# Where the transfers of x and the residuals stand in one DMA queue, and how x is totaled

**Trace summary.** One profiled execution on the slowest core, in us unless ns is written; L12 is line 12 of the kernel. 1 busy time (PEld: TensorE's weight loads), 2 busy tenths in 40 slices (PEclk: granted clock), 3 DMA queues, 4 the chain that ended last, 5 costly groups with the idle time before them and its releaser, 6 DMA issues.

```text
span 933.5 us, 21142 instructions
## 1 busy us (share of the span) xinstructions
PE 915.6 (98%) x9502; PEld 784.9 (84%) x9502; DVE 452.9 (49%) x1008; ACT 135.5 (15%) x371; POOL 52.1 (6%) x86
## 2 busy tenths in 40 slices
PE   8989999998999999999999999999999999999997
PEld 5889999994555568999899898998989989888886
DVE  3999999983466464312223232232324445343233
ACT  5524324150011000100000000000000000000000
POOL 3133232100000000000000000000000000000000
PEclk9999999999999999999999999999999999999999
DMA  9999999940000000000000000000000000000000
GB/s 298 152 129 106 117 107 117 106 75 2 1 1 1 1 1 1 1 1 1 1 1 1 1 2 1 1 1 1 1 1 1 2 1 1 1 13 22 14 24 24
DMA packets 24751, 31.17 MB, mean 33 GB/s; under 512 B 1504, under 2 KB 22496, under 8 KB 24160
## 3 DMA queue, kind: packets, MB, share of 16 engines
q0 software_dynamic: 18416, 20.45, 21.0%
q1 hardware_dynamic: 5968, 9.44, 2.8%
q10 hardware_dynamic: 288, 0.13, 0.1%
HBM read 78.25 MB, written 2.10 MB: 86 GB/s over the span
## 4 chain that ended last, share of the span: by engine, by line
PE 92%; DMA 4%; DVE 2%; issue 1%; POOL 0%; ACT 0%; SPq 0%; DVEq 0%
PE bank L1483 60%; PE bank L1379 12%; PE bank L1286 5%; PE bank L1289 5%; PE bank L1288 5%; PE bank L1408 3%; DMA work<-x_nodes 2%; DMA adj<-adj_blocks 1%; DVE work L725 1%; DMA adj<-in_t 1%; PE bank L1392 1%; PE bank L1369 0%; PE bank L1333 0%; PE bank L1401 0%; POOL adj L421 0%
## 5 line engine op out<-in xcount | busy, mean ns | idle before, releaser
L1483 PE MATMUL bank<-work,adj 128*128 128x256 f16 x5120 | 565.0, 273 | 0.0
L1483 PEld LDWEIGHTS bank<-work,adj 128*128 128x128 fp8e4 x5120 | 499.6, 98 | 57.4
L1286 PE MATMUL bank<-xh,work 128*128 (+1 forms) x1024 | 175.2, 220 | 5.8 <-DVE work L725 4.9
L1190 DVE SCALAR_TENSOR_TENSOR h<-bank,scales,h 128x256 f32<-128x256 f32 x64 | 30.8, 483 | 301.3 <-ACT h L693 301.3
L1289 PE MATMUL bank<-xh,work 128*128 (+1 forms) x1024 | 175.1, 220 | 0.0
L1288 PE MATMUL bank<-xh,work 128*128 (+1 forms) x1024 | 175.1, 220 | 0.0
L725 DVE SCALAR_TENSOR_TENSOR work<-h,r_words,adj 128x1024 f32<-128x1024 f32 x128 | 159.2, 1279 | 9.9 <-DMA adj<-adj_blocks 3.9
L1379 PE MATMUL bank<-adj,work 128*128 128x512 fp8e4 x512 | 115.1, 379 | 0.0
L1286 PEld LDWEIGHTS bank<-xh,work 128*128 128x128 f16 x1024 | 100.2, 98 | 8.8 <-issue 6.7
L1288 PEld LDWEIGHTS bank<-xh,work 128*128 128x128 f16 x1024 | 100.2, 98 | 0.7 <-issue 0.7
L1289 PEld LDWEIGHTS bank<-xh,work 128*128 128x128 f16 x1024 | 100.2, 98 | 0.0
(11 more groups left out here) (172 smaller groups left out, 398.0 us busy)
## 6 DMA issues: line engine op xcount, KB each, us to landing
adj<-adj_blocks POOLq DMA_DIRECT2D x64, 256.0 KB, 19.8
adj<-in_t SPq DMA_DIRECT2D x4, 1024.0 KB, 9.5
adj<-x_nodes SPq DMA_DIRECT2D x4, 512.0 KB, 15.5
work<-x_nodes POOLq DMA_DIRECT2D x4, 512.0 KB, 9.8
out<-h SPq DMA_DIRECT2D x7, 256.0 KB, 2.3
tmp<-x_nodes POOLq DMA_DIRECT2D x3, 512.0 KB, 17.7
tmp<-x_nodes SPq DMA_DIRECT2D x1, 512.0 KB, 3.4
th<-theta SPq DMA_DIRECT2D x1, 320.0 KB, 23.1
```

Of the source, the lines that this page charges most:

```text
L1190: last = stt(new_b3[:, 2 * pair:2 * pair + 2, :], sums(n)[pair][:, :, 0, :], scale, low_sums(n, pair), ALU.mult, ALU.add)
L1286: mm(att_acc(c, t), top, y_top, start=(first and t % PER_BANK == 0), stop=False, skip_group_check=True)
L1483: last = mm(sums(n)[u // 2][:, u % 2, :, :].rearrange("p q d -> p (q d)"), adj3[:, j, t * P:(t + 1) * P], src[:, j, :, :].rearrange("p q d ...
```

**Starting point.**

| | us |
|---|---|
| median of three runs | 937.3 |
| the profiled execution | 935.25 |
| its span, first to last instruction | 933.5 |
| busy in it: TensorE, VectorE, ScalarE, GpSimd | 915.6, 452.9, 135.5, 52.1 |

**Reference program.**

```
f1, f2 = (inlayer2 @ W1.T) @ w2 + b2, (inlayer2 @ W1.T) @ w3 + b3
logits = adj * (f1[:, None] + f2[None, :])
coefs  = softmax(leaky_relu(logits, 0.01) - 1e9 * (1 - (adj > 0)), axis=1)
x = layernorm(x + coefs @ x)
x = layernorm(x + relu(row_normalized(0.5*adj + 0.5*I) @ x @ W.T + b))     # layer 2
x = layernorm(x + chebyshev(adj, x, theta, 5 orders))                       # layer 3
x = layernorm(x + adj @ x)                                                  # layer 4
```

**Modification.** The pieces of x are added later, behind loads 10, 16, 17 and 19, and loads 16 and 17 go ahead of 14 and 15. TensorE, not VectorE, sums what is left (`total_x`, behind tile 39), over all partitions at once. The lone-row products become one for a tile of rows, with 64 partitions of which two are not zero; those of span 0 move into span 1, behind tile 43. The first chunk of `in2` comes in two halves, and SyncE waits for load 0 ahead of chunk 2. F rows 4 to 7 stand behind tiles 1, 2, 4 and 6 (4 and 5 stood ahead of tile 0, 6 and 7 behind tiles 3 and 4). y's lower parts are spread to tile 18. The residuals go behind loads 36, 50 and 63, the inverses behind tiles 48, 69, 101, the shifts behind tiles 72, 100, 118, the norm steps behind tile 40, the part-scale steps behind tile 76. TensorE's wait ahead of spans 2 and 3 is for ScalarE's scaling, not for h1. Four memsets leave GpSimd, five small ones join VectorE's start. The careful path's loop over spans on TensorE is a loop in the code.

```diff
@@ SyncE
+                if c == 2:
+                    sp.wait_ge(adj_in[0], 16)
+                if c == 0:
+                    sp.dma_start(in2[:, c, :, 0:WIDE], in2_t[:, c, :, 0:WIDE]).then_inc(in2_half_in, 16)
+                    sp.dma_start(in2[:, c, :, WIDE:], in2_t[:, c, :, WIDE:]).then_inc(in2_in[c], 16)
+                else:
+                    sp.dma_start(in2[:, c, :, :], in2_t[:, c, :, :]).then_inc(in2_in[c], 16)
@@ GpSimd
-        LIMITS_AT = 30
-        RESIDUAL_AT = (27, 45, 61)
+        LIMITS_AT = 38
+        RESIDUAL_AT = (36, 50, 63)
+        SUM_X_LOADS = (10, 16, 17, 19)
...
-            add_x(0)
-            for load in range(4, 8):
+            for load in range(4, 10):
                 load_adj(load)
-            add_x(1)
-            load_adj(8)
-            load_adj(9)
-            add_x(2)
             pool.wait_ge(f_row_done, QUADS)
-            for load in range(10, LOADS):
+            for load in (*range(10, 14), 16, 17, 14, 15, *range(18, LOADS)):
                 if load == 14:
                     pool.wait_ge(y_ready, T)
                 load_adj(load)
-                if load == 11:
-                    add_x(SPANS - 1)
+                if load in SUM_X_LOADS:
+                    add_x(SUM_X_LOADS.index(load))
                 if load in RESIDUAL_AT:
                     add_residual(RESIDUAL_AT.index(load))
@@ ScalarE
+                act.wait_ge(x_totaled, 1)
+                act.wait_ge(const_ready, 2)
+                nc.scalar.mul(x_alone[:, 0:D], x_total, ALONE)
+                nc.scalar.mul(alone_x[:, 0:D], x_total[0:2 * LONE_AT, :], ALONE_X).then_inc(alone_high_ready, 1)
@@ VectorE
+            nc.vector.memset(alone_row, 0.0).then_inc(lone_zeroed, 1)
+            nc.vector.memset(alone_x[0:LONE_AT, D:DX], N * ALONE_X)
+            nc.vector.memset(alone_x[LONE_AT:2 * LONE_AT, D:DX], 0.0)
+            dve.wait_ge(lone_zeroed, 1)
+            nc.vector.memset(alone_row[0:1, :], ALONE_ROW)
+            nc.vector.memset(alone_row[LONE_AT:LONE_AT + 1, :], ALONE_ROW).then_inc(lone_ready, 1)
...
-            JOIN_AT, SHIFT_AT = 5, {1: 28, 2: 28, 3: 24}
+            JOIN_AT, SHIFT_AT = {T + 16: 0, 2 * T + 5: 1, 3 * T + 5: 2}, {2 * T + 8: 0, 3 * T + 4: 1, 3 * T + 22: 2}
...
-                    if n == T + 10:
+                    if n == T + 8:
                         norm_steps()
-                    if n == SUM_X_AT:
-                        sum_x()
-                    if n == SUM_X_AT + 3:
+                    if n == T + 11:
                         alone_low()
@@ TensorE
+            def total_x():
+                pe.wait_ge(x_wide_in[SPANS - 1], 16)
+                pe.wait_ge(part_scale_var, 1)
+                for t in range(CHUNK_TILES):
+                    last = mm(x_total, ones[:, :], x_wide[:, t * D:(t + 1) * D], start=(t == 0),
+                              stop=(t == CHUNK_TILES - 1))
+                last.then_inc(x_totaled, 1)
+            def alone(c):
...
+                for t in range(SPAN_TILES):
+                    last = mm(att_acc(c, t), alone_row[0:2 * LONE_AT, :], alone_x, start=False, stop=False,
+                              skip_group_check=True)
+                last.then_inc(att_done, 1)
-            TURN_AFTER = {0: 3, 1: 4, 3: 5, 6: 6, 8: 7}
-            ROW_AFTER = {3: 6, 4: 7}
+            TURN_AFTER = {0: 3, 3: 4, 5: 5, 7: 6, 9: 7}
+            ROW_AFTER = {1: 4, 2: 5, 4: 6, 6: 7}
...
                 if c >= 2:
-                    pe.wait_ge(h1_ready, SPAN_TILES * (c - 1))
-                groups = FIRST_GROUPS if c == 0 else 1
+                    pe.wait_ge(att_scaled, SPAN_TILES * (c - 1))
+                groups = (FIRST_GROUPS, ALONE_GROUPS, 1, 1)[c]
...
-                for c in range(SPANS):
+                with pe.Fori(0, SPANS) as c:
                     pe.wait_ge(diag_ready, c + 1)
```

More of the change, by code:

```diff
@@ L54, in gnn_kernel @@
     ALONE = 2.0 ** -60
-    ALONE_ROW, ALONE_X = 2.0 ** -14, 2.0 ** -9
+    LONE_AT = 32
+    ALONE_ROW, ALONE_X = 2.0 ** -11, 2.0 ** -12
     WARM = 5, 4
@@ L129, in gnn_kernel @@
         alone_row = th_scaled[:, 0:D // 2].bitcast(fp16)
[L130 removed]
+        alone_x = th_scaled[0:2 * LONE_AT, D // 2:D // 2 + DX].bitcast(fp16)[:, 0:DX]
         rows = sb("rows", [P, 2 + D])
@@ L180, in gnn_kernel @@
         in2_in = [sem(f"in2_in{c}") for c in range(SPANS)]
+        in2_half_in = sem("in2_half_in")
         x_in = [sem(f"x_in{c}") for c in range(SPANS)]
@@ L192, in gnn_kernel @@
         const_ready = sem("const_ready")
+        lone_zeroed = sem("lone_zeroed")
+        lone_ready = sem("lone_ready")
         ones_ready = sem("ones_ready")
@@ L215, in gnn_kernel @@
         y_ready = sem("y_ready")
-        x_wide_in = sem("x_wide_in")
-        x_summed = sem("x_summed")
+        x_wide_in = [sem(f"x_wide_in{k}") for k in range(SPANS)]
+        x_totaled = sem("x_totaled")
         alone_high_ready = sem("alone_high_ready")
@@ L298, in gnn_kernel @@
         UNROLL = SLOTS
-        LIMITS_AT = 30
-        RESIDUAL_AT = (27, 45, 61)
+        LIMITS_AT = 38
+        RESIDUAL_AT = (36, 50, 63)
+        SUM_X_LOADS = (10, 16, 17, 19)
+        x_total = bank[6][:, 2 * D:3 * D]
         FIRST_GROUPS = 5
+        ALONE_GROUPS = 3
         EXP_GROUPS = ((0, 4), (4, 8), (8, 16), (16, 24), (24, 32))
@@ L411, in _ @@
             nc.gpsimd.memset(eps_col[:, :], EPS).then_inc(const_ready, 1)
[L412 to L415, removed]
+            nc.gpsimd.memset(x_alone[:, D:DX], N * ALONE).then_inc(const_ready, 1)
             def load_adj(load):
@@ L426, in add_x @@
                 if k >= 1:
-                    pool.wait_ge(x_wide_in, 16 * k)
+                    pool.wait_ge(x_wide_in[k - 1], 16)
                 pool.dma_start(x_wide.rearrange("p (t d) -> p t d", t=CHUNK_TILES),
                                x_nodes[:, k * CHUNK_TILES:(k + 1) * CHUNK_TILES, :],
-                               accum_op=ALU.add if k >= 1 else ALU.bypass).then_inc(x_wide_in, 16)
+                               accum_op=ALU.add if k >= 1 else ALU.bypass).then_inc(x_wide_in[k], 16)
             def add_residual(c):
@@ L553, in _ @@
             f_row(3)
-            f_row(4)
             e_and_r(2)
             y_high(2)
+            f_row(4)
             f_row(5)
@@ L569, in _, with alone_and_squares @@
             fix_u(1)
[L570 to L576, removed]
+            def alone_and_squares():
+                act.wait_ge(x_totaled, 1)
+                act.wait_ge(const_ready, 2)
+                nc.scalar.mul(x_alone[:, 0:D], x_total, ALONE)
+                nc.scalar.mul(alone_x[:, 0:D], x_total[0:2 * LONE_AT, :], ALONE_X).then_inc(alone_high_ready, 1)
+                act.wait_ge(y_high_ready, T)
+                nc.scalar.activation(y_squares, y_parts[:, :, 0, 0:D], ACT.Square, accum_out=limits[:, 4:5])\
+                    .then_inc(y_squared, 1)
+            alone_and_squares()
             def att_root(c):
@@ L592, in _ @@
                     act.wait_ge(norms_done, 1)
+                else:
+                    act.wait_ge(h1_ready, SPAN_TILES * c)
                 for t in range(SPAN_TILES):
@@ L893, in _ @@
             r_low(0)
-            SUM_X_AT = 27
             U_AT = {23: 2, 25: 3, T + 2: 4, T + 4: 5, 2 * T + 2: 6, 2 * T + 4: 7}
-            COLS_AT = {0: 2, 1: 3, 3: 4, 5: 5, 8: 6, 10: 7}
-            R_AT = {1: 1, 4: 2, 8: 3, 12: 4}
-            Y_AT = {0: 0, 1: 2, 2: 4, 3: 6, 4: 8, 5: 10, 6: 12, 7: 14, 9: 16, 10: 18, 11: 20, 12: 22, 13: 24, 14: 26, 15: 28, 16: 30}
-            JOIN_AT, SHIFT_AT = 5, {1: 28, 2: 28, 3: 24}
+            COLS_AT = {0: 2, 1: 3, 5: 4, 7: 5, 9: 6, 11: 7}
+            R_AT = {1: 1, 4: 2, 9: 3, 13: 4}
+            Y_AT = {0: 0, 1: 2, 2: 4, 3: 6, 4: 8, 5: 10, 6: 12, 7: 14, 10: 16, 11: 18, 12: 20, 13: 22, 15: 24, 16: 26, 17: 28,
+                    18: 30}
+            JOIN_AT, SHIFT_AT = {T + 16: 0, 2 * T + 5: 1, 3 * T + 5: 2}, {2 * T + 8: 0, 3 * T + 4: 1, 3 * T + 22: 2}
             H1_LOW_AT = {2 * T + 14: 0, 3 * T + 12: 1, 4 * T - 1: 2}
@@ L926, in _ @@
                         flag_steps()
[L927 to L931, removed]
+                    if n in JOIN_AT:
+                        att_inverse(JOIN_AT[n])
+                    if n in SHIFT_AT:
+                        att_shift(SHIFT_AT[n])
                     if n in H1_LOW_AT:
@@ L1255, in f_row @@
             def f_row(q):
-                if q % 2 == 0:
+                if q == 0:
+                    pe.wait_ge(in2_half_in, 16)
+                elif q == 1 or q % 2 == 0:
                     pe.wait_ge(in2_in[q // 2], 16)
@@ L1290, in weigh @@
                 last.then_inc(weight_used, 1)
-            TURN_AFTER = {0: 3, 1: 4, 3: 5, 6: 6, 8: 7}
-            ROW_AFTER = {3: 6, 4: 7}
+            def total_x():
[6 more added lines that the diff above has]
+            def alone(c):
+                if c == 0:
+                    pe.wait_ge(lone_ready, 1)
+                    pe.wait_ge(x_alone_ready, 1)
```

(10 more changed lines are left out.)

12 lines of the change are left out of this document (3 added, 9 removed).

**Outcome.** New time over old: 1.0074, so slower.

The changed kernel took 943.81 us (median of four runs, 943.46 to 944.33), the kernel before 937.22 on the same chip (four runs, 936.18 to 938.05): a ratio of 1.0074, with a 95% interval of 1.0062 to 1.0087. It is slower by 6.6 us. The forecast was 940.6 with a range of 935.6 to 944.2, so time and direction lie within it, but the loss is twice the 3.3 forecast.

The account below looks back on a forecast made before the run. TensorE, busy 98% of the span, was taken to bound the kernel, with DMA engines full until near 196.3 us. Late residual +5.8 and shorter branch -2.5 gave +3.3 on 937.3: 940.6 us, range 935.6 to 944.2.

Parts of the forecast that it names:

- The residual: Third residual behind load 63 lands at 197.5; VectorE waits at the last shift, attention ends 5.8 us later (4.4 to 7.3).
- the dent: Rival: piece 2 of x waits for piece 1 with one load behind it, DMA engines idle, up to 2.5 us.
- The clock: Within a rival: a 4 us wait ahead of tile 119 could drop TensorE to 1.2 GHz, +1.36 each for one or two tiles.
- The branch: TensorE's 3.54 us hole behind attention shrinks to about 1.05 with the loop: -2.5, bounds 0 and -3.54.
- Load 14 and the start: First tile near 16 to 18, start counted 0; load 14 lands at 70.1, tile 28 starts at 71.5 after waiting 4 to 7.
- the jump still stalls: Rival: the loop's jump behind attention saves nothing, +5.8, 943.1 us; chance 0.20.
- The total of x: Behind tile 39, TensorE's eight fp32 products take 2.5 us, at most 3.0; up to 1.0 more waiting for norm steps.
- The lone rows: Eight lone-row products fewer on TensorE in each of four spans, 0.45 us less each.
- residual in time: Rival: transfers cost 4 us or more less, VectorE meets no wait at tile 118; -1.0, 936.3 us; chance 0.20.
- all gained: Rival: neither load 14 nor the residual holds TensorE; -7.2 with the branch, 930.1 us; chance 0.05.
- hole or clock: Rival: idle DMA engines between pieces of x, up to 2.5 us, 943.1, or a slower TensorE clock; chance 0.10.

Follow-up runs that it names:

- E2: Kernel before with only the third residual moved behind load 63 and the last shift behind tile 118: 945.65 us, ratio 1.0095.
- E3: Changed kernel with the third residual put back behind load 61 and the last shift behind tile 122: 937.73 us, ratio 1.0011 to the kernel before.
- E1: Kernel before with only the careful path's loop over spans on TensorE made a loop in the code: 932.41 us, ratio 0.9951.
- E4: Changed kernel with the first input chunk whole and without SyncE's wait for load 0: 941.36 us, ratio 1.0054 to the kernel before.
- E5: Changed kernel with the first input chunk whole again, SyncE's wait for load 0 kept: 942.0 us, ratio 1.0069 to the kernel before.
- the pair of versions: Changed kernel with E4's start, natural load order, pieces, residuals and steps re-placed: 932.16 us; the same with f rows, turns and y as before: 928.84.
- E6: E4 with the pieces of x behind loads 10, 16, 15 and 21: 939.43 us, ratio 1.0035 to the kernel before.
- the second version: Changed kernel with E4's start, natural load order, re-placed pieces, residuals and steps, and f rows, turns and y as before: 928.84 us, ratio 0.9922.

**Why the prediction was right, and where it was off.**

**The residual.** Right in mechanism, off in one term. That the third residual decides, through VectorE's order, was forecast and is shown by E2 and E3. Its landing was the term that was mis-sized: it was taken two loads later than before, with no more work for the engines and no dent, so 197.5, found 201.85. Nothing before tile 118 was to matter; the start mattered all the same, through the DMA engines. The half chunk was counted only for what TensorE gains at the start, not for what its packets cost the engines; the dent stood among the rivals with "up to 2.5" and cost 2.2. VectorE's wait (6.78) and TensorE's (4.49) came out near the 6.5 and 4 forecast (its own terms give 205.5 - 200.7 = 4.8 for the second) although tile 119 came 4.4 later than forecast, because tile 28 had come 3.6 later too, and all behind it. That agreement is luck: two errors of like size.

**The clock.** It stood under a rival, with +1.36 for each of one or two tiles; it came, and cost 1.62. It belonged in the sum: a wait of 4 us ahead of tile 119 was itself part of the forecast. That it would also fall in the start was not foreseen.

**The branch.** Taken as -2.5, with -3.54 as a bound; it is the bound (no hole in the changed kernel, 0.20 in E1). The row chosen for it, ScalarE passing the test within 1.05, was itself bounded by the copy that ran beside it and so gave an upper limit of the cost. The rival "the jump still stalls" fell with E1.

**Load 14 and the start.** Tile 0 at 16 to 18 was right (17.49). Load 14 was to land at 70.1 and tile 28 to start at 71.5; VectorE had it at 73.66 and the tile started at 75.09. The order of the queue was counted, the dent, which falls ahead of it, was not; E4, which has a dent too (share 0.59 and 0.63 from 63 to 65 us) but the whole chunk, has load 14 at 71.3, so here too the half chunk has its part. (GpSimd issued it as soon as the third piece was issued, from 65.81, and not when that had landed, as the prediction says; its sum does not use this.) The wait for it was 2.73 on VectorE and not 4 to 7, as the early gain was gone by then: TensorE waited 2.79 ahead of tile 0 and 2.50 for the chunk of f row 4, now behind tile 1, the granted clock fell to 0.50 behind each of these waits, and tile 17 started at 56.80 against 52.63 before. The f rows in the tiles' way do not explain that alone, for in E5 they stand in the same places, the waits are short, the clock stays at 1.00 and tile 17 starts at 50.88; there the wait for load 14 is 5.89, as forecast. The prediction took 0 for all of this because a later transfer decides. That holds for this kernel; the pair of versions shows the 3.3 us behind that cover.

**The total of x.** 1.86 us on TensorE from 93.94 to the next tile's first product, against 2.5 forecast, and a wait of 0.69 within the 0 to 1.0 given. The lone rows saved what was forecast.

**The sum.** +5.8 - 2.5 = +3.3 was forecast; in the profiled executions it is +11.8 (10.64 + 1.62 - 0.5) less 3.5. Both sides were too small, by 6.0 and by 1.0, and the error is the difference. That the time lies inside the range is in part luck: with the branch at the forecast -2.5 it would have been some 944.8, above the upper end of 944.2. The rivals "residual in time" and "all gained" fell; "hole or clock" came true beside the forecast, not in its place.

**What to carry to other kernels.**

Where transfers fill the time, a transfer that moves from the front to the end of a queue has to be followed to the last engine that waits in order behind it; two constants cost nearly 9 us here (E2), and in the changed kernel an earlier first tile repaid none of it. A chain in which each transfer waits for the one before needs enough other transfers queued behind each link; one load was too little, three were enough (E6). A wait that you forecast on TensorE belongs in the sum together with the slow products behind it, and work that fills such a wait is best left there (the f rows of the second version).

**What the runs showed of the hardware.**

- The granted clock fell behind waits of 4.49, 2.79 and 2.50 us (after), and also behind one of 2.75 in E5, where it was 1.00 until 208 us, with products from 207.36, and 0.53, 0.50 and 0.50 in the next three us. Yet behind the hole of 3.54 us in the kernel before, products ran at the full clock (0.61 for eight), and behind one of 3.44 in E2 at half (1.01). So the length of the wait alone did not decide; what did is open.
- A jump over 512 instructions on TensorE, counted from the code, came with a hole of 3.54 us, and over a quarter of them with one of 0.20 (E1).
- With a transfer of 1 MB cut in two halves with rows half as long the last residual landed 2.2 and 2.5 us later than in E4 and E5, though no byte was added; one trace of each.
- After the second piece of x the share was down to 0.37 with one load of 2.49 us queued behind it. Why the step from one piece to the next takes longer than that load is open.
